# Computing the shared expert's first 512 rows as two extra blocks of the routed-expert stage

## The diff under test

The shared stage computes row blocks 1 to 7 only. `h` of block 0 is stored as it is at the stage's start. The sixteen chunks are split over seven blocks: four in the first (one per tile), two in each of the others. The shared expert's split weights, which lie in SBUF, are stored behind the routed experts' in DRAM. The routed stage gets two more blocks, 39 and 40 counted from zero, of rows 0 to 511, with the shared expert's weights and plain loads of rows; their results are added to `h` on chip. The reload of `h` moves from the start of the time mix to SyncE's program of the routed stage, behind the last addition in DRAM.

```diff
+NALL = NRB + BLK // RB
@@ shared_expert_stage
+        DONE = NB - 1
                 def store_rows(i):
-                    sp.wait_ge(s.out, BT * (i + 1))
+                    if i:
+                        sp.wait_ge(s.out, BT * i)
                     sp.dma_start(scratch["h_acc"][i * BLK:(i + 1) * BLK, :].rearrange("(t p) d -> p t d", p=P), chip.h[:, BT * i:BT * (i + 1)]).then_inc(s_h0, 16)
+                def store_weights():
+                    rows = slice(E * P, (E + 1) * P)
...
+                    for v, tile in enumerate((shared.w13_hi, shared.w13_lo)):
+                        sp.dma_start(w13[:, :, v], tile[:].bitcast(F32).rearrange("p j k c -> p j (k c)")).then_inc(s_kept, 16)
+                    for v, tile in enumerate((shared.w2_hi, shared.w2_lo)):
+                        sp.dma_start(w2[:, :, v], tile[:].bitcast(F32)).then_inc(s_kept, 16)
                 split.load(sp, 0)
                 split.load(sp, 1)
+                store_rows(0)
                 for k in range(split.count):
                     split.store(sp, k)
                     if k + 2 < split.count:
                         split.load(sp, k + 2)
-                    if k % 2 == 0 and k >= 2:
+                    if k % 2 == 0 and k >= 4:
                         store_rows(k // 2 - 1)
+                    if k == 12:
+                        store_weights()
...
@@ tensor
-                with pe.Fori(1, NB, 1) as i:
+                with pe.Fori(1, DONE, 1) as i:
@@ scalar
-                        if j % 2:
-                            split.high(act, j // 2, 32 * i)
+                        if first:
+                            split.high(act, j % 2, 32 * (j // 2))
+                        elif j % 2:
+                            split.high(act, j // 2, 32 * (i + 1))
@@ vector
-                        if j % 2:
-                            split.low(dve, j // 2, 2 * i + j // 2)
+                        if first:
+                            split.low(dve, j % 2, j)
+                        elif j % 2:
+                            split.low(dve, j // 2, 2 * (i + 1) + j // 2)
@@ routed_experts_stage, sync
                 def load_w13(n, t):
+                    if n >= NRB:
+                        sp.wait_ge(s_ph, 2 * NT2 * (n - 2) + 2 * t + 2)
+                        sp.dma_start(w13[n % 2][:, 2 * t:2 * t + 2].rearrange("p j v k c -> p (j v k c)"),
+                                     scratch["w13_split"][E * P:(E + 1) * P, 4 * W * t:4 * W * (t + 1)]).then_inc(s_w13[n % 2][t], 16)
+                        return
...
-                for n in range(NRB):
+                for n in range(NALL):
...
+                sp.wait_ge(s_y[(NRB - 1) % RING], 16 * RT * ((NRB - 1) // RING + 1))
+                for i in range(NB):
+                    sp.dma_start(chip.h[:, BT * i:BT * (i + 1)], scratch["h_acc"][i * BLK:(i + 1) * BLK, :].rearrange("(t p) d -> p t d", p=P)).then_inc(got[i], 16)
@@ gpsimd
                 def gather(n):
                     pool.wait_ge(s_tr, n - RING + 1)
+                    if n >= NRB:
+                        for t in range(RT):
+                            tile = RT * (n - NRB) + t
+                            pool.dma_start(x_in[:, n % RING, t], scratch["xn"][tile * P:(tile + 1) * P, :]).then_inc(s_x[n % RING], 16)
+                        return
...
@@ vector
+                def own_rows(n):
+                    dve.wait_ge(got[0], 16)
+                    dve.wait_ge(s_out, RT * (n + 1))
+                    h = chip.h[:, RT * (n - NRB):RT * (n - NRB + 1)]
+                    dve.tensor_tensor(h, h, y_out[:, n % RING], ALU.add).then_inc(s_own, 1)
...
-                low(NRB - 1, NT2 - 1)
-                results(NRB - 2)
-                results(NRB - 1)
+                low(NALL - 1, NT2 - 1)
+                for n in range(NALL - 2, NALL):
+                    results(n)
+                    own_rows(n)
@@ time_mix_stage, sync
                 for i in range(NB):
-                    sp.dma_start(chip.h[:, BT * i:BT * (i + 1)], h_acc[i * BLK:(i + 1) * BLK, :].rearrange("(t p) d -> p t d", p=P)).then_inc(s_got[i], 16)
-                for i in range(NB):
-                    sp.wait_ge(s_got[i], 16)
+                    sp.wait_ge(got[i], 16)
```

More of the change, by code:

```diff
@@ L1399, in shared_expert_stage @@
         s_h0 = sem("shared_sum_stored")
+        s_kept = sem("shared_weights_stored")
+        DONE = NB - 1
         def bias(j, q):
@@ L1408, in store_rows @@
                 def store_rows(i):
-                    sp.wait_ge(s.out, BT * (i + 1))
+                    if i:
+                        sp.wait_ge(s.out, BT * i)
                     sp.dma_start(scratch["h_acc"][i * BLK:(i + 1) * BLK, :].rearrange("(t p) d -> p t d", p=P), chip.h[:, BT * i:BT * (i + 1)]).then_inc(s_h0, 16)
+                def store_weights():
+                    rows = slice(E * P, (E + 1) * P)
+                    w13 = scratch["w13_split"][rows, :].rearrange("p (j v c) -> p j v c", j=NJ, v=2)
+                    w2 = scratch["w2_split"][rows, :].rearrange("p (j v c) -> p j v c", j=NJ, v=2)
+                    for v, tile in enumerate((shared.w13_hi, shared.w13_lo)):
+                        sp.dma_start(w13[:, :, v], tile[:].bitcast(F32).rearrange("p j k c -> p j (k c)")).then_inc(s_kept, 16)
+                    for v, tile in enumerate((shared.w2_hi, shared.w2_lo)):
+                        sp.dma_start(w2[:, :, v], tile[:].bitcast(F32)).then_inc(s_kept, 16)
                 split.load(sp, 0)
                 split.load(sp, 1)
+                store_rows(0)
                 for k in range(split.count):
@@ L1426, in _ @@
                 sp.wait_ge(s_h0, 16 * NB)
+                sp.wait_ge(s_kept, 64)
             @block.gpsimd
@@ L1444, in body @@
                 def body(i, first=False):
-                    x = [(chip.x_block(chip.x_hi, k, i), chip.x_block(chip.x_lo, k, i)) for k in range(KT)]
+                    x = [(chip.x_block(chip.x_hi, k, i + 1), chip.x_block(chip.x_lo, k, i + 1)) for k in range(KT)]
                     for j in range(NJ):
@@ L1449, in _ @@
                 body(0, first=True)
-                with pe.Fori(1, NB, 1) as i:
+                with pe.Fori(1, DONE, 1) as i:
                     body(i)
                 for j in range(NJ - LAG, NJ):
-                    pe_down(pe, u, s, NB - 1, j)
+                    pe_down(pe, u, s, DONE - 1, j)
             @block.scalar
@@ L1459, in tiles @@
                         act_tile(act, u, s, i, j, bias, first, second)
-                        if j % 2:
-                            split.high(act, j // 2, 32 * i)
+                        if first:
+                            split.high(act, j % 2, 32 * (j // 2))
+                        elif j % 2:
+                            split.high(act, j // 2, 32 * (i + 1))
                 tiles(0, first=True)
                 tiles(1, second=True)
-                with act.Fori(2, NB, 1) as i:
+                with act.Fori(2, DONE, 1) as i:
                     tiles(i)
-                act_high(act, u, s, NB - 1, NJ - 1)
+                act_high(act, u, s, DONE - 1, NJ - 1)
             @block.vector
@@ L1472, in results @@
                     for t in range(BT):
-                        h = chip.h[:, ds(BT * i + t, 1)]
+                        h = chip.h[:, ds(BT * (i + 1) + t, 1)]
                         dve.tensor_tensor(h, h, b2[:], ALU.add).then_inc(s_b2, 1)
@@ L1489, in _ @@
                 body(0, first=True)
-                with dve.Fori(1, NB, 1) as i:
+                with dve.Fori(1, DONE, 1) as i:
                     body(i)
-                dve_low(dve, u, s, NB - 1, NJ - 1)
-                results(NB - 1)
+                dve_low(dve, u, s, DONE - 1, NJ - 1)
+                results(DONE - 1)
 class MixWeights:
@@ L1669, in step, with routed_experts_stage @@
         dve.scalar_tensor_tensor(out=dst, in0=raw, scalar=self.limits[:, 0, k:k + 1], in1=self.below[:, :], op0=ALU.is_gt, op1=ALU.subtract).then_inc(self.used, 1)
-def routed_experts_stage(chip, a, route, scratch, mix, tern):
+def routed_experts_stage(chip, a, route, scratch, mix, tern, got):
     nc = chip.nc
@@ L1731, in routed_experts_stage @@
         s_ys = sem("y_weighted")
+        s_own = sem("shared_rows_added")
         s_y = [sem(f"y_added{r}") for r in range(RING)]
@@ L1746, in load_up_biases @@
                 def load_up_biases(n):
+                    if n >= NRB:
+                        sp.wait_ge(s_st, 4 * NT2 * (n - 1))
+                        sp.dma_start(b13[:, n % 2], a["b13"][E * P:(E + 1) * P, :]).then_inc(s_b13[n % 2], 16)
+                        return
                     e = sp.value_load(route.expert[0:1, listed(n):listed(n) + 1], min_val=0, max_val=E - 1)
@@ L1752, in load_w2 @@
                 def load_w2(n):
+                    if n >= NRB:
+                        sp.wait_ge(s_dn[NT2 - 1], n - 1)
```

(44 more changed lines are left out.)

## The program it belongs to

```python
xn = layernorm(h)                       # 4096 rows x 256
score = softmax(xn @ gate_w.T)          # 8 experts; the 2 best of score + gate_b are used
def expert(x, w1, b1, w3, b3, w2, b2):  # 256 -> 2*512 twice -> 512 -> 256
    y = (x @ w1 + b1) * (x @ w3 + b3)
    g, l = minimum(y[..., ::2], 7), clip(y[..., 1::2], -7, 7)
    return (g * sigmoid(1.702 * g) * (l + 1)) @ w2 + b2
h = h + expert(xn, shared weights) + sum over the 2 chosen e of score[e] * expert(xn, weights e)
h = h + time_mix(layernorm(h))          # needs the finished h
```

## Baseline

| | us |
|---|---|
| median of 3 runs | 1946.55 (1945.42 to 1955.6) |
| profiled execution, its own time | 1946.97 |
| its span | 1945.2 |
| PE busy | 1603.1 (82%) |
| VectorE (DVE) busy | 1477.9 (76%) |
| ScalarE (ACT) busy | 1021.2 (53%) |
| GpSimd (POOL) busy | 279.1 (14%) |

### Profiler output for the unedited kernel

How to read it: one execution, slowest core, us unless ns; L and a number is a source line. 1 busy time by engine, 2 the same in 40 slices (tenths; PEclk the granted TensorE clock), 3 DMA queues, 4 the chain that set the end, 5 groups by cost and what they waited for, 6 DMA issues and landing times. The chain is left out here.

```text
span 1945.2 us, 29662 instructions
## 1 busy us (share of the span) xinstructions
PE 1603.1 (82%) x9792; PEld 1358.4 (70%) x9792; DVE 1477.9 (76%) x2930; ACT 1021.2 (53%) x1692; POOL 279.1 (14%) x228
## 2 busy tenths in 40 slices
PE   1066675659899789999999999938998499996998
PEld 1033443558788689999999999924554488885887
DVE  8958999657687657777777777748999677776766
ACT  0068885324344335444444444428887455554776
POOL 0000000017501004334333333310000000000000
PEclk9577887559999989999999999969999799998999
DMA  6244443415756383526544354330000100000001
GB/s 187 86 167 160 162 144 114 136 51 93 146 171 178 139 345 69 152 46 182 171 127 98 67 155 131 58 98 0 1 0 0 49 1 0 0 0 1 23 22 44
DMA packets 104161, 183.60 MB, mean 94 GB/s; under 512 B 27296, under 2 KB 82336, under 8 KB 99440
## 3 DMA queue, kind: packets, MB, share of 16 engines
q1 hardware_dynamic: 87024, 161.66, 25.5%
q0 software_dynamic: 17024, 20.53, 6.3%
HBM read 269.37 MB, written 70.14 MB: 175 GB/s over the span
## 5 line engine op out<-in xcount | busy, mean ns | idle before, releaser
L110 PE MATMUL p_r<-xs_hi,w_r 128*128 128x256 f32 x1248 | 355.8, 285 | 8.6 <-DMA w_r<-w_split 8.6
L112 PE MATMUL p_r<-xs_hi,w_r 128*128 128x256 f32 x1248 | 352.2, 282 | 0.0
L111 PE MATMUL p_r<-xs_lo,w_r 128*128 128x256 f32 x1248 | 352.0, 282 | 0.0
L110 PEld LDWEIGHTS p_r<-xs_hi,w_r 128*128 128x128 f32 x1248 | 236.1, 189 | 9.0 <-issue 9.0
L111 PEld LDWEIGHTS p_r<-xs_lo,w_r 128*128 128x128 f32 x1248 | 236.2, 189 | 0.0
L112 PEld LDWEIGHTS p_r<-xs_hi,w_r 128*128 128x128 f32 x1248 | 236.0, 189 | 0.0
L1884 ACT ACTIVATE lin_r<-p_r,b 128x256 f32<-128x256 f32 x312 | 129.9, 467 | 154.5 <-issue 126.8
L1787 POOL DMA_INDIRECT h_acc<-y_out,slot_token x78 | 127.2, 1631 | 357.2 <-ACT y_out L1872 304.5
L2096 PE MATMUL p_j<-xa,wm_f 128*128 128x512 f32 (+1 forms) x384 | 169.6, 599 | 1.8 <-ACT gate L2186 1.8
L1939 DVE SCALAR_TENSOR_TENSOR g_r<-p_r,b,lin_r 128x256 f32<-128x256 f32 x156 | 68.3, 480 | 96.3 <-ACT lin_r L1884 96.3
L2096 PEld LDWEIGHTS p_j<-xa,wm_f 128*128 128x128 f32 x384 | 73.1, 192 | 90.0 <-issue 89.7
(11 more groups left out here) (401 smaller groups left out, 4480.8 us busy)
## 6 DMA issues: line engine op xcount, KB each, us to landing
w_r<-w_split SPq DMA_DIRECT2D x78, 2048.0 KB
w_r<-w_split SPq DMA_DIRECT2D x39, 1024.0 KB
w_split<-chunk_a SPq DMA_DIRECT2D x16, 1024.0 KB, 5.3
w_split<-chunk_s SPq DMA_DIRECT2D x16, 1024.0 KB, 4.1
chunk_a<-in_w SPq DMA_DIRECT2D x16, 512.0 KB, 3.4
chunk_s<-in_w SPq DMA_DIRECT2D x16, 512.0 KB, 3.6
b<-in_b_out SPq DMA_DIRECT2D x39, 128.0 KB, 2.1
h<-in_x SPq DMA_DIRECT2D x4, 1024.0 KB, 7.9
```

Source lines behind the costliest of these rows:

```text
L110: pe.matmul(out, w_hi, m_hi, start=(first and k == 0), stop=False)
L111: pe.matmul(out, w_hi, m_lo, start=False, stop=False)
L112: mm = pe.matmul(out, w_lo, m_hi, start=False, stop=(last and k == n - 1))
```

## Timing with the edit

Slower: a run takes 3.6% more time than it did.

| | us |
|---|---|
| before, median of 3 runs | 1946.55 (1945.42 to 1955.6) |
| after, median of 3 runs | 2016.56 (2013.7 to 2021.32) |
| ratio | 1.0355, 95% interval 1.0334 to 1.0377 |
| span of the profiled execution | 1945.2 before, 2011.9 after |

What follows compares the result with a forecast made beforehand. Bounds: TensorE in both expert stages, weight splitting in the shared stage's first half, latency at the routed stage's end. +29.3 - 11 - 13 = +5 us gave 1951 us, 8 in 10 between 1938 and 1961.

Steps and rivals of the forecast that it cites:

- Two routed blocks cost 29.3 us, even on TensorE.: Expert stages: one shared block (29.2 us) becomes two routed ones, +29.3 us, no net change in TensorE work.
- 574 us for the 39 blocks: Routed stage before the change: 39 blocks of 256 rows, 14.7 us each, with no idle TensorE.
- The shared stage saves only 11 of its 29 us, for the splitting of weights cannot go faster.: Shared stage, first half: the weight-splitting chain bounds it, so dropping a 29.2 us block saves 11 us.
- the chunk forecast to be converted near 538: Shared stage: chunk 7, due at the third block's end, converted near 538 instead of 549.33.
- The 5 MB of kept weights: After the chunk loads: storing the shared expert's kept weights, 5 MB, was to fit in later slack.
- The gap at the end of the stage shrinks by 13 us, from 26.4 to 13.4.: Routed stage's end: additions and reload of h run under the two extra blocks; TensorE idles 13.4 us, not 26.4.
- the failed step: Expert stages: the claim that two routed blocks add 29.3 us, even with the removed shared block on TensorE.
- The strongest way to the other side: the shared stage loses its whole 29 us.: Shared stage: chunks keep pace with seven blocks, kernel about 1934 us; faster by over 0.5% was given 0.18.
- 0.23 to a slower kernel: Whole kernel: chance given to a time slower by over 0.5%; within 0.5% got 0.59.

## Afterwards

### Why the prediction was wrong

The forecast was 1951 us, 5 us more than before; the kernel took 2016.56 us. The main cause is the order in which GpSimd queues its work in the routed stage. The change puts the gather of block n+3 behind the addition of block n-1, which waits for that block's results, so each gather goes out one block later. Where 5 MB of new weights are in the queues at that time, the rows land after TensorE needs them: seven waits of 4.7 to 7.1 us each, and behind each a stretch of TensorE at half clock that cost another 1.8 to 2.8 us. With the late gathers kept but the loads of new experts' weights left out, only the two waits at the shared expert's weights were left (1953.28 us, one run). With the old order put back and all else of the change kept, the kernel took 1946.69 us beside 1938.44 us of the kernel before, measured on one chip, 8 us more in place of 70. The new order alone, in the kernel before, cost 50.7 us (1989.16 us).

**"Two routed blocks cost 29.3 us, even on TensorE."** This is the step that failed. The price of a block was right: with the old order back, the routed stage grew by 28.5 us. Wrong was that the other 39 blocks would keep their pace. The stage grew by 86.3 us, 57 of them stalls. The pace of 14.7 us without idle TensorE was a fact of the old queue order, in which a gather went out about 20 us before its rows were needed (issued at 880.42, its transposes at 900.36); in the new one it is about 5 us (issued at 879.67, TensorE free at 885.1), and the slowest landing already took 12.3 us before the change. The prediction treated the rewritten loop of gathers and additions as a mere longer count and never asked what it queues ahead of what. The forecast's 574 us for the 39 blocks was also the length of a window that starts 16 us into the stage, which took 588.0 us; the price of 14.7 us a block does not hang on it.

**"The shared stage saves only 11 of its 29 us, for the splitting of weights cannot go faster."** The mechanism was right, the size a little too good: it saved 8.9 us in the first pair of traces. ScalarE's waits for chunks grew from 12.8 to 32.2 us, and the chunk forecast to be converted near 538 was converted at 541.79. The profile of the kernel after, ScalarE's timeline:

```profile
462.37 1.27 ACT L514 ACTIVATE chunk_s<-chunk_s 128x1280 fp32r<-128x1280 f32 x1 [10.65 <-DMA chunk_s<-in_w]
...
481.94 1.27 ACT L514 ACTIVATE chunk_s<-chunk_s 128x1280 fp32r<-128x1280 f32 x1 [14.38 <-DMA chunk_s<-in_w]
...
541.79 1.27 ACT L514 ACTIVATE chunk_s<-chunk_s 128x1280 fp32r<-128x1280 f32 x1
```

Most of this wait, 25.0 us, lies at the third and the fourth of the four conversions asked of the first block: each needs its buffer's earlier chunk stored before it can be loaded. In the traces taken with the experiments the stretch took 241.8 us with the shared stage untouched, and with the changed one 236.0 us (old gather order) and 233.9 us (no loads of new experts' weights), a saving of 5.8 and 7.9 us; so 6 to 9 us is what these runs show. The 5 MB of kept weights did fit: from the last shared matmul to the routed stage's first transposes it was 6.4 us before and 6.5 us after.

**"The gap at the end of the stage shrinks by 13 us, from 26.4 to 13.4."** Right: 13.8 us in the kernel after, from the last matmul at 1344.5 to the time mix's first transposes (13.5 us with the old gather order). VectorE waited 2.1 us for the reload, which the forecast did not have. The wait came between the last sums and left the gap near its forecast. The timelines of VectorE and TensorE there:

```profile
1345.50 0.69 DVE L1973 TENSOR_TENSOR h<-h,y_out 128x512 f32<-128x512 f32 x1 [2.08 <-DMA h<-h_acc]
...
1346.97 0.69 DVE L1973 TENSOR_TENSOR h<-h,y_out 128x512 f32<-128x512 f32 x1
```

```profile
1358.35 1.97 PE L2129 MATMUL p_t<-ident,xn 128*128 128x128 f32 x8 [13.85 <-ACT xn L2191]
```

**The sum without the failed step** was +5 us and the run that leaves that step's cause out measured +8.3 us. The 3 us between them lie mainly in the shared stage, which saved 5.8 us there in place of 11. Without its stalls the change is still no gain: 28.5 us of added blocks against 6 to 9 us from the shared stage and 13 us from the gap.

**"The strongest way to the other side: the shared stage loses its whole 29 us."** It did not come: the stage became 8.9 us shorter. The forecast gave 0.23 to a slower kernel, but named no way by which the time would rise much.

### What to carry to other kernels

When a loop that issues transfers from one in-order engine is rewritten, write down the issue sequence of both versions: a loop with one fewer step of lead looks like a change of bounds, and cost 50.7 us by itself here. Price the lead of a prefetch against its slowest landing, not its median: here landings had a median of 2.9 us and a longest of 12.3 us in the kernel before, and 5 us of lead is enough for the median but not for the longest. A stage with no idle time on its bound engine says nothing of how much lead its loads have left.

### What the runs showed of the hardware

A gather of 128 rows of 1 KB, issued by GpSimd just after SyncE had issued two 2 MB loads, released its reader 12.5 us after its issue, in a stretch with the DMA engines 0.85 busy at 320 GB/s; the median of all such gathers is 2.9 us. The Trainium skill, page "DMA: Bandwidth & Descriptors", section "Anatomy of one DMA — SWDGE (gpsimd) path", gives a fit of 2.0 us plus the bytes over 436,000 per us, an estimate of 2.3 us for these 128 KB; the median agrees roughly, and the gather beside the weights is five times that. The same page, section "Queues, rings and completion order", says that each DMA engine takes turns between its queue rows packet by packet; no run here shows it. Why a small gather nevertheless came so late beside the loads was not tested.

A wait of 7.08 us of TensorE, from 885.1 to 892.18, was followed by matmuls of 0.41 us at a granted clock of 0.50 (the 1.2 GHz level) until 895.6, and then by matmuls of 0.28 us at 1.00 (the 2.4 GHz level). Over the long waits this and the slow transposes make about 16 us, the 57 less the 41.2 of waiting itself: more than a quarter of what the stalls cost.

The untouched shared stage took 249.1 us in the first trace of the kernel before and 241.8 us in the trace of the kernel with the gather order alone changed, with waits of ScalarE for chunks of 12.8 and 2.0 us. Why they differ is not shown. A saving of 6 to 9 us in such a stretch is not to be read from one pair of traces.
